# In-place scans, a second u buffer, the D term at the closing, and gate products and normalising on other engines

**Profiler page.** How to read it: one execution, slowest core, us unless ns; L and a number is a source line. 1 busy time by engine, 2 the same in 40 slices (tenths; PEclk the granted TensorE clock), 3 DMA queues, 4 the chain that set the end, 5 groups by cost and what they waited for, 6 DMA issues and landing times. The chain is left out here.

```text
span 2388.5 us, 39557 instructions
## 1 busy us (share of the span) xinstructions
PE 2252.5 (94%) x14205; PEld 1817.8 (76%) x14205; DVE 2146.2 (90%) x2917; ACT 1744.9 (73%) x2931; POOL 1854.8 (78%) x1032
## 2 busy tenths in 40 slices
PE   9999999999999999999999998746999999999996
PEld 5677777777777777777777766645999999999995
DVE  6999999999999999999999999986787787787785
ACT  6989989999899999998998998842344334444445
POOL 5899999999999999999999999953336436436466
PEclk9999999999999999999999999976999999999998
DMA  3122222222122222221222211112122322322353
GB/s 114 63 63 72 72 81 71 72 71 81 62 72 72 80 72 72 71 81 62 72 72 80 72 63 63 62 71 75 32 67 45 85 67 45 87 65 45 88 193 144
DMA packets 88722, 178.93 MB, mean 75 GB/s; under 512 B 9152, under 2 KB 51904, under 8 KB 88528
## 3 DMA queue, kind: packets, MB, share of 16 engines
q1 hardware_dynamic: 73648, 154.11, 19.4%
q0 software_dynamic: 14880, 22.29, 5.2%
HBM read 140.20 MB, written 36.18 MB: 74 GB/s over the span
## 5 line engine op out<-in xcount | busy, mean ns | idle before, releaser
L1105 DVE TENSOR_TENSOR_SCAN hst<-da,dbu 128x512 f32<-128x512 f32 x1008 | 1173.5, 1209 | 16.1 <-ACT da L806 10.5
L612 POOL TENSOR_TENSOR dbu<-du,b_all 128x2048 f32<-128x2048 f32 x254 | 1154.5, 4547 | 22.3 <-DVE hst L1105 22.3
L806 ACT ACTIVATE da<-delta,a_neg 128x512 f32<-128x512 f32 x1008 | 694.2, 697 | 99.4 <-DVE hst L1105 94.0
L2464 PE MATMUL gu<-x_part,w_part 128*128 128x384 f32 (+1 forms) x2304 | 484.0, 359 | 2.1 <-DVE silu L2285 1.4
L2464 PEld LDWEIGHTS gu<-x_part,w_part 128*128 128x128 f32 x2304 | 401.5, 188 | 32.9 <-issue 3.4
L1272 PEld LDWEIGHTS hd<-ident,hst 128*128 128x128 f32 x2040 | 241.6, 142 | 183.0 <-issue 121.0
L772 ACT ACTIVATE hTC<-w,c_tok 128x512 f32<-128x512 f32 x510 | 349.8, 686 | 18.0 <-PE w L1272 12.7
L1190 PE MATMUL gen<-xT,w_u 128*128 128x512 f32 x720 | 360.8, 596 | 0.1
L1272 PEld LDWEIGHTS w<-ident,hst 128*128 128x128 f32 x2040 | 244.6, 141 | 141.7 <-issue 96.7
L1272 PE MATMUL hd<-ident,hst 128*128 128x128 f32 x2040 | 314.0, 277 | 33.1 <-DVE yacc L991 25.3
L991 DVE SCALAR_TENSOR_TENSOR yacc<-hd,c_tok,yacc 128x512 f32<-128x512 f32 x457 | 334.9, 733 | 11.1 <-PE hd L1272 6.1
(11 more groups left out here) (350 smaller groups left out, 2842.4 us busy)
## 6 DMA issues: line engine op xcount, KB each, us to landing
b_all<-b_rows SPq DMA_DIRECT2D x128, 512.0 KB, 3.6
xT<-in_xT SPq DMA_DIRECT2D x16, 514.0 KB, 5.1
xT_r<-in_xT SPq DMA_DIRECT2D x16, 512.0 KB, 5.0
x_rows<-in_x SPq DMA_DIRECT2D x16, 512.0 KB, 3.8
w_raw<-in_wg SPq DMA_DIRECT2D x8, 1024.0 KB, 5.0
w_raw<-in_wu SPq DMA_DIRECT2D x8, 1024.0 KB, 7.2
w_raw<-in_wd SPq DMA_DIRECT2D x8, 1024.0 KB, 9.6
x_dram<-x SPq DMA_DIRECT2D x15, 512.0 KB, 3.0
```

What stands on the lines that cost most here:

```text
L612: nc.gpsimd.tensor_tensor(dbu[DBU[n]][:], du[parity][:], b_n, ALU.mult).then_inc(dbu_ready, 1)
L806: nc.scalar.activation(da_bank[t % 2][:], delta[parity][:, t, :], ACT.Exp, scale=a_neg[:, t, n:n + 1]).then_inc(da_ready, 1)
L1105: nc.vector.tensor_tensor_scan(hst[DBU[n]][:, t, :], decay[:], dbu[DBU[n]][:, t, :], 0.0, ALU.mult, ALU.add).then_inc(scanned, 1)
L2464: last = nc.tensor.matmul(gu_bank[n % 2][i][:, 0:width(n)], gu_part[wp][:, i, kk, f * P:(f + 1) * P], x_part[xp][:, kk, tokens_of(j)], sta ...
```

**Timings so far.**

| | before |
|---|---|
| time, median of 3 runs | 2390.38 us (2389.72 to 2390.45) |
| span of the profiled execution | 2388.5 us |
| busy in the span: PE, DVE, ACT, POOL | 2252.5, 2146.2, 1744.9, 1854.8 us |
| DVE busy in 500 to 1000 us, in 1000 to 1500 us | 493.63 us, 493.49 us |
| PE busy in the same two stretches | 491.64 us, 477.79 us |
| ACT busy in the same two stretches | 455.51 us, 451.70 us |
| POOL busy in the same two stretches | 475.44 us, 473.48 us |
| granted TensorE clock, mean over the span | 0.979 of full speed |

**Reference program.**

```python
u, res = jnp.split(x @ W_in, 2, axis=-1)
u = silu(conv3(u))                               # three taps along the sequence
dt, Bm, Cm = jnp.split(u @ W_x, [16, 32], axis=-1)
delta = softplus(dt @ W_dt + b_dt)
deltaA = exp(delta * A)                          # per token, channel, state
deltaB_u = delta * u * Bm
h = deltaA * h + deltaB_u                        # scan along the sequence
y = sum over states of h * C
y = y + u * D_param
y = y * silu(res)
x = layernorm(x + y @ W_out)                     # then: x = layernorm(x + experts(x))
```

**Modification.** Scans write over their input: POOL puts the product into one of four `hst` buffers and DVE scans it there, so POOL waits until the state four back has been turned. u gets two buffers. The D term of blocks 0 and 1 is no longer copied into `yacc`; PE adds it into the PSUM bank at the closing, and `yacc` starts by a scaled copy of state 0 on ACT in place of the sums of state 0 on DVE. The gate products move from POOL to DVE and read PSUM, so ACT's copies to `yT` fall away. Normalising moves from ACT to POOL. The residual sums are two products of 512 columns in place of four of 256. The bias of delta becomes a row of the product; xd is made with tokens on partitions and turned afterwards. The second last chunk stashes three states in place of two. Slot tables are shifted.

```diff
-VECTOR_READ = ("o0", "o1")
+VECTOR_READ = ("C0", "C1", "o0", "o1")
-SEED_AT, ACC_READ_AT = (8, 10), (7, 12)
-NORM_AT = (39, 43, 45, 49)
-GATE_AT = {5: 1, 6: 0}
+START_AT = (6, 8)
+GATE_AT = {4: ("C", 0), 7: ("acc", 0), 9: ("acc", 1), 16: ("C", 1)}
+NORM_AT = {10: (0, 1), 11: (2, 3)}
-STASH[CHUNKS - 2] = {5: "w0", 6: "w1"}
...
# POOL
-nc.gpsimd.tensor_tensor(yT[:, :, span], yT[:, :, span], gate[:, :, span], ALU.mult
-                        ).then_inc(gated, 1)
+for l in NORM_AT[n]:
+    nc.gpsimd.tensor_scalar(x1[:, l, :], resid[:, l, :], rstd[:, l:l + 1], shift[:, l:l + 1],
+                            ALU.mult, ALU.add).then_inc(x1_ready, 1)
...
+pool.wait_ge(hd_ready, (c * NST + done + 1) * LB)      # done = n - 4
+pool.wait_ge(w2_ready, (c * NST + done + 1) * LB)
-nc.gpsimd.tensor_tensor(dbu[DBU[n]][:], du[parity][:], b_n, ALU.mult).then_inc(dbu_ready, 1)
+nc.gpsimd.tensor_tensor(hst[n % HB][:], du[parity][:], b_n, ALU.mult).then_inc(dbu_ready, 1)
...
# ACT
-last = nc.scalar.activation(yacc[other][:, j, :], bank[:], ACT.Copy)                       # ud
-last = nc.scalar.activation(yT[:, :, j * P:(j + 1) * P], bank[:]..., ACT.Copy)             # C
-nc.scalar.activation(yT[:, :, (LB + i) * P:(LB + i + 1) * P], acc_bank[i][:], ACT.Copy
-                     ).then_inc(acc_read, 1)
-nc.scalar.activation(x1[:, l, :], resid[:, l, :], ACT.Identity, bias=shift[:, l:l + 1],
-                     scale=rstd[:, l:l + 1]).then_inc(x1_ready, 1)
+def start_rows(s, l):
+    ...
+    act.wait_ge(hd_ready, c * NST * LB + l + 1)
+    nc.scalar.activation(yacc[s.parity][:, l, :], hd_bank[:], ACT.Copy,
+                         scale=c_tok[s.parity][:, l, RANK + NST:RANK + NST + 1]).then_inc(started, 1)
...
# DVE
-if late and l == 1:
+if n == 0 or late and l == 1:
     return                                             # add_state
...
-for l in O_BLOCKS[int(name[1])]:
-    nc.vector.tensor_tensor(resid[:, l, :], gen_bank[...][:, l % 2 * DM:(l % 2 + 1) * DM],
-                            x_rows[:, l, :], ALU.add).then_inc(rows_summed, 1)
+nc.vector.tensor_tensor(resid[:, first:first + 2, :], gen_bank[...][:].rearrange(
+    "p (l d) -> p l d", l=2), x_rows[:, first:first + 2, :], ALU.add).then_inc(rows_summed, 1)
+def gate_rows(s, what, i):
+    ...
+    dve.wait_ge(gate_ready, c)
+    nc.vector.tensor_tensor(yT[:, :, l * P:(l + 1) * P], source, gate[:, :, l * P:(l + 1) * P], ALU.mult
+                            ).then_inc(gated, 1)
...
-nc.vector.tensor_tensor_scan(hst[DBU[n]][:, t, :], decay[:], dbu[DBU[n]][:, t, :],
+nc.vector.tensor_tensor_scan(hst[n % HB][:, t, :], decay[:], hst[n % HB][:, t, :],
                              0.0, ALU.mult, ALU.add).then_inc(scanned, 1)
...
# PE
-last = nc.tensor.matmul(bank[:], w_x[:, part, :], u[:, part, :], start=part == 0, stop=part == DT - 1)   # xd
+for t in range(DT):
+    last = nc.tensor.matmul(bank[:, part * P:part * P + XD], u[other][:, t, part * P:(part + 1) * P],
+                            w_x[:, t, 0:XD], start=t == 0, stop=t == DT - 1)
-for t in range(DT):                                                                                      # ud
-    last = nc.tensor.matmul(bank[:, t * P:(t + 1) * P], u[:, t, j * P:(j + 1) * P],
-                            diag_d[:, t, :], start=True, stop=True)
+for t in range(DT):                                                                                      # C, part 0
+    last = nc.tensor.matmul(bank[:, t * P:(t + 1) * P], diag_d[:, t, :],
+                            u[other][:, t, j * P:(j + 1) * P], start=t == 0, stop=False, ...)
```

More of the change, by code:

```diff
@@ L40 @@
 GATE = [f"r{t}" for t in range(DT)]
-FRONT = ["xd", "ud0", "ud1", "cT"] + [f"d{t}" for t in range(DT)]
+FRONT = ["xd", "xT"] + [f"d{t}" for t in range(DT)]
 RAW = [f"u{t}" for t in range(DT)]
 CLOSE = ["C0", "C1", "o0", "o1", "xt0", "xt1", "lg"]
-VECTOR_READ = ("o0", "o1")
+VECTOR_READ = ("C0", "C1", "o0", "o1")
 EARLY_SLOT, EARLY_AT, EARLY_BANK, EARLY_STATE = 20, 15, 1, 4
@@ L85 @@
 TOP_AT, TOP_EXP_AT, TOP_MAX_AT = 13, 57, (32, 56)
[L88 to L91, removed]
+HB = 4
+CARRY_BACK = 3
+CARRY_HELD = NST - CARRY_BACK
 FIRST_DECAY_AT = 55
 STASH = {c: {5: "extra", 6: "gap", 14: "row0"} for c in range(TOK // CL)}
-STASH[CHUNKS - 2] = {5: "w0", 6: "w1"}
 STASH[CHUNKS - 1] = {5: "u0", 6: "u1", 7: "u2", 8: "u3", 9: "extra", 10: "w0", 11: "w1", 12: "w2", 13: "w3", 14: "w4"}
@@ L106, in sums_before, with gates_until @@
 def sums_before(c):
-    return sum(NST * LB - len(STASH[k]) for k in range(c))
+    return sum((NST - 1) * LB - len(STASH[k]) for k in range(c))
 def sums_until(c, n, l):
-    own = sum(LB - (m in STASH[c]) for m in range(n))
+    own = sum(LB - (m in STASH[c]) for m in range(1, n))
     return sums_before(c) + own + (1 if l == 0 or n in STASH[c] else 2)
+def gates_until(c, what, i):
+    return (c - 1) * len(GATES) + GATES.index((what, i)) + 1
 def stashed_until(c, n):
     return sum(len(STASH[k]) for k in range(c)) + sum(m <= n for m in STASH[c])
+BIAS_ROW = 64
 BG = 2
@@ L127 @@
 RELU_ON_ACT = (2, 3)
-LEAD_FILLS = 12
+LEAD_FILLS = 10
 LEAD_READS = 0
@@ L155, in __init__ @@
             slots = fill_at["C1"][1:]
-            slots = [slots[min(m, len(slots) - 1)] for m in range(1 + len(STASH[c - 1]))]
+            slots = [slots[min(m, len(slots) - 1)] for m in range(2 + len(STASH[c - 1]))]
             fill_at = {**fill_at, "C1": (fill_at["C1"][0], *slots)}
@@ L191, in nth_read, with wait_bank @@
         return self.base_read() + sorted(read, key=lambda x: self.read_at[x]).index(name)
-    def wait_bank(self, pe, name, ring_read, rows_summed, scanned):
+    def wait_bank(self, pe, name, ring_read, rows_summed, gated, scanned):
         same = [x for x in self.fills if self.fill_at[x][0] == self.fill_at[name][0]]
         k = same.index(name)
-        if k and same[k - 1] in VECTOR_READ:
-            pe.wait_ge(rows_summed, self.c * LT - (LB if same[k - 1] == "o0" else 0))
+        if k and same[k - 1] in ("o0", "o1"):
+            pe.wait_ge(rows_summed, self.c * 2 - (1 if same[k - 1] == "o0" else 0))
+        elif k and same[k - 1] in ("C0", "C1"):
+            pe.wait_ge(gated, gates_until(self.c, "C", int(same[k - 1][1])))
         else:
@@ L270, in attention @@
         u_raw = sb("u_raw", [P, DT, CL])
-        u = sb("u", [P, DT, CL])
+        u = [sb(f"u{i}", [P, DT, CL]) for i in range(2)]
         gate = sb("gate", [P, DT, CL])
@@ L275, in attention @@
         xdT = sb("xdT", [P, CL])
-        c_tok = [sb(f"c_tok{i}", [P, LT, XD]) for i in range(2)]
+        c_flat = [sb(f"c_tok{i}", [P, (LT - 1) * XD + P]) for i in range(2)]
+        c_tok = [t[:, 0:LT * XD].rearrange("p (l q) -> p l q", l=LT) for t in c_flat]
         yacc = [sb(f"yacc{i}", [P, LB, DI]) for i in range(2)]
         b_all = [sb(f"b_all{i}", [P, BG, CL]) for i in range(2)]
-        dbu = [sb(f"dbu{i}", [P, DT, CL]) for i in range(3)]
-        hst = [sb(f"hst{i}", [P, DT, CL]) for i in range(3)]
+        hst = [sb(f"hst{i}", [P, DT, CL]) for i in range(HB)]
         hTC = [sb(f"hTC{i}", [P, DI]) for i in range(4)]
@@ L298, in attention @@
         shift = sb("shift", [P, LT])
-        extra = sb("extra", [P, DT, P])
-        stash = {"gap": yT[:, :, P:2 * P], "extra": extra[:]}
+        extra = [sb(f"extra{i}", [P, DT, P]) for i in range(4)]
+        stash = {"gap": yT[:, :, P:2 * P], "extra": extra[0][:]}
+        stash.update({f"s{i}": extra[1 + i][:] for i in range(3)})
         stash.update({f"row{i}": resid[:, 2 * i:2 * i + 2, :].rearrange("p l (a q) -> p (l a) q", q=P)
@@ L327, in attention @@
         lead_u = sem("lead_u")
+        row_set = sem("row_set")
         lead_copied = sem("lead_copied")
@@ L515, in _ @@
             nc.gpsimd.memset(xdT[:], 0.0).then_inc(consts_set, 1)
+            for c_pad in c_flat:
+                nc.gpsimd.memset(c_pad[:, LT * XD:], 0.0).then_inc(consts_set, 1)
+            pool.wait_ge(consts_set, N_PADS + 2)
+            nc.gpsimd.memset(xdT[BIAS_ROW:BIAS_ROW + 1, :], 1.0).then_inc(row_set, 1)
+            pool.wait_ge(row_set, 1)
             nc.gpsimd.memset(minus_half[:], -0.5).then_inc(consts_set, 1)
@@ L561, in chunk @@
                         nc.gpsimd.tensor_tensor(shift[:], minus_mean[:], rstd[:], ALU.mult).then_inc(shift_ready, 1)
+                    if n in NORM_AT and s.close:
+                        pool.wait_ge(shift_ready, c)
+                        wait_over(pool, x1_stored, c * 32 - 32)
+                        if c > 1:
+                            pool.wait_ge(ring_read, s.base_read())
+                        for l in NORM_AT[n]:
+                            nc.gpsimd.tensor_scalar(x1[:, l, :], resid[:, l, :], rstd[:, l:l + 1], shift[:, l:l + 1],
+                                                    ALU.mult, ALU.add).then_inc(x1_ready, 1)
                     if n == ADD_AT and s.front:
@@ L575, in chunk @@
                         pool.wait_ge(u_ready, c + 2)
```

(151 more changed lines are left out.)

120 lines of the change are left out of this document (46 added, 74 removed), and 17 rows, old and new, of tables (FILL_AT, FIRST_FILL_AT).

**Predicted.** The prediction took DVE to set the pace in the 16 chunks up to about 1560 us: about +10.5 us of path from DVE's work, less 4 us from ACT's relief, sum +6.5 us, 2397 us; range 2386 to 2407 us.

**Outcome.** The edit cost 3.2% of the run time.

The kernel after takes 2466.49 us (median of four runs, 2465.66 to 2467.86) against 2390.10 us, a ratio of 1.0321 with a 95% interval of 1.0307 to 1.0336: 76.4 us slower. The span of the profiled execution grew from 2388.5 to 2464.3 us.

A forecast was written before the change was run, and what follows sets the result against it.

The forecast's parts named there:

- That the end moves by DVE's work, and that only idle time could be won: In the 16 chunks up to about 1560 us, DVE's work moves the end; relieving other engines wins only about 13 us idle.
- That the D term matters as ACT's copies only: Per chunk on ACT, two copies of the D term are replaced by two copies of state 0; no PE cost given.
- DVE's added work: On DVE, gate products +40.9 us, sums -23.5 and -0.7, residual sums -4.5: net +12.2 us busy, about +10.5 us of path.
- Scans in place cost the same: On DVE, a scan that writes over its input was taken to cost the same as before.
- POOL is not what DVE waits for: POOL loses its gate products, but that was given no gain, since DVE does not wait for POOL.
- ACT's relief gives back 4 us: ACT loses four copies and four normalisings per chunk, about 5 us; this takes back 4 us of DVE's waits in all.

**Why the prediction was wrong.**

The main cause of the 76.4 us is the D term of blocks 0 and 1 (u times D, made by PE), which moved from late slots of the chunk (45 and 54) into the closing of the previous chunk (slots 1 and 7 of the next). With these products left out the kernel took 2419.7 us in place of 2466.5 us: 46.8 us.

- **That the end moves by DVE's work, and that only idle time could be won.** The prediction took DVE's waits on PE and ACT, 12 us in 1000, as something the change could only shrink. This is the step that failed: waits can grow. DVE's idle time between 500 and 1500 us went from 12.9 to 52.1 us (1000 us less the busy time of DVE in the two halves).
- **That the D term matters as ACT's copies only.** The prediction counted two copies lost and two gained on ACT, and never asked where PE would now make the products: on PE they stood at nothing in its sum. Two blocks of products, 1.16 us each, entered a stretch of 33.2 us in which DVE had been busy for 33.0 us. Worse than their work was their wait: the bank they write still held a gate projection that ACT had not read, so PE stood idle for 29.6 us in the 15 closings, with the turned rows that DVE needs queued behind. Asking for the same products one and two slots later took 33.9 us off; leaving them out, 12.9 us more. With the same products made at the old slots a steady chunk took 97.8 us, against 97.6 us without them. That PE was full does not set the bad place apart: before the change it idled for 1.65 us in slots 0 to 20, and for only 0.06 us in slots 42 to 63, which held these products. The Trainium skill, "TensorE: Matmul & The Clock Gate", section "Step-by-step: what each phase is for", says that matrix products stay in program order and only weight loads are pulled ahead. The trace agrees: the turns behind the blocked product did not pass it, and DVE's sum came 1.10 us late.
- **DVE's added work.** Forecast at 12.2 us of summed instruction times and 10.5 us of path; the page's busy time, which counts overlaps once and so stands for the path, grew by 12.9 us (2146.2 to 2159.0). Gate products took 665 to 677 ns (682 assumed), the wide residual sums 672 ns (680 assumed). The size was near, but partly by luck: by the counts and means of DVE's groups the summed times grew by about 5 us only, as the 1008 scans took 1204 ns each in place of 1209, and the rest of the growth is neighbours that overlapped less.
- **Scans in place cost the same.** Right for the scan itself: 1204 ns against 1209.
- **POOL is not what DVE waits for.** Wrong, by a small amount: DVE now waits about 1 us per chunk before the last state. In the kernel before, POOL finished that product just in time: in one chunk it ended at 891.33 us (886.78 and 4.55), and DVE scanned it from 891.43 us. So DVE could win next to nothing in the slots ahead of it. With a fifth buffer for the scans in place POOL never waited for PE, and the kernel gained 4.6 us.
- **ACT's relief gives back 4 us.** Not borne out. ACT's busy time fell by 63.5 us (1744.9 to 1681.4), about 4 us per chunk, but DVE's waits for ACT's decay between 500 and 1500 us grew from 3.6 to 13.5 us, and stood at 9.7 us even without the D products. In slots 41 to 51 DVE's waits did fall, from 0.86 to 0.33 us per chunk (gaps between DVE's instructions, mean of chunks 2 to 13), about 8 us in 15 chunks. But with the D products and their copies back at their old slots they were 0.66 us, so the larger part of that fall came with the products' leaving. And it turned up again as the new wait for POOL at slot 60, 0.97 us per chunk: POOL makes delta, du and the last product in one row there, and a DVE that arrives sooner waits for it.

The two instructions meant under POOL, kernel before:
```profile
886.78 4.55 POOL L612 TENSOR_TENSOR dbu<-du,b_all 128x2048 f32<-128x2048 f32 x1
```
```profile
891.43 2.34 DVE L1105 TENSOR_TENSOR_SCAN hst<-da,dbu 128x512 f32<-128x512 f32 x2
```

The account: 33.9 us for PE's blocked wait, 12.9 us for the D products' presence in the closing, 29.6 us for the rest (2419.7 less 2390.1 us). In the rest, measured without the D products, DVE was busy 8.6 us longer than in the kernel before (2154.8 against 2146.2 us) and idled about 1.3 us more per chunk (2.45 against 1.13 us). Of that, about 5 us were shown to hang on the fourth buffer; the waits of 0.5 us at slots 16 and 20 were seen but their causes not isolated. In the trace ACT's read of a gate projection, three slots later than before, runs directly ahead of the decay for slot 16, and an output projection runs on PE directly ahead of the late turn for slot 20; both are only argued from the order.

**What to carry to other kernels.**

Before moving work that is "only" a few small products, look at the place where it lands: which buffer it writes, who reads that buffer last, and what stands behind it in the queue. PE's idle time in the stretch did not tell the places apart here (1.65 us in 33 us where the products cost 46.8 us, 0.06 us in 32 us where they nearly cost nothing). An instruction placed before its buffer is free held up everything behind it on PE; putting it right behind the buffer's last reader was worth 34 us for two changed slot numbers. And treat a small wait of the pacing engine as something that a change can multiply, not as a stock that can only be used up.

**What the runs showed that was not expected.**

Large waits of an engine can be harmless: POOL waited 72 us in 1000 for PE's turned rows, and a fifth buffer that removed these waits gave 4.6 us in the whole kernel, while POOL waited nearly as long as before in sum (110.5 in place of 112.3 us), mostly for DVE. The same kernel lost 33.9 us to two waits of PE of about 2 us per chunk in sum. The 15 closings hold 29.6 us of them, so their removal gave back at least as much as the wait itself.

Work can be hidden where a second engine is about as slow: the D products and their copies at the old slots cost DVE 1.06 us per chunk, yet the chunk grew by 0.2 us, since DVE had otherwise waited 0.96 us for POOL.
